# A graph network's convolutions: ScalarE makes the two casts of the message's split, and the receivers' one-hot moves in front of the first subtraction

## The diff under test

ScalarE's step gets a new first stage for step j - 5. It waits for R (`v_r`) and for the step whose matmuls have left that buffer of Rp, casts R to Rp0, waits for `rest` (`v_rest`), and casts rest to Rp1; each cast raises `a_part`. Its evacuation of psw and the store stand behind it as before. VectorE no longer casts and no longer drains in the split: R raises `v_r`, P follows it at once, then VectorE waits for the first `a_part` and subtracts, then waits for the second and subtracts again, which raises `v_msg`. The seven `Oh` of the step go through a new helper `expanded`, called with the full range at the place where they stood.

```diff
@@ -795,40 +796,36 @@
                         eng.reduce_sum(gt[k8][:, GA:G, :], own[:, :, :, :], axis=AX.X)
                         eng.drain()
-                    def message_parts(eng, k):
-                        eng.tensor_copy(Rp[k][:, :, 0, :], R[k][:, :, :])
-                        eng.drain()
-                        eng.tensor_tensor(rest[:, :, :], R[k][:, :, :], Rp[k][:, :, 0, :], ALU.subtract)
-                        eng.drain()
-                        eng.tensor_copy(Rp[k][:, :, 1, :], rest[:, :, :])
-                        eng.drain()
-                        return eng.tensor_tensor(Rp[k][:, :, 2, :], rest[:, :, :], Rp[k][:, :, 1, :], ALU.subtract)
+                    def expanded(h, t, first, end):
+                        for g in range(first, end):
+                            last = eng.tensor_scalar(Oh[t % 2][:, g, :], dl[h][:, t % 2 * XP * 128:(t % 2 + 1) * XP * 128],
+                                                     iog[:, g:g + 1], None, ALU.is_equal)
+                        return last
                     def step(j, i, b):
+                        k, k8 = (b - L_LN) % 2, (b - L_LN) % 8
+                        t = b - L_PT
+                        h = (t // 2) % 2
                         if stage(j, 0):
                             landed(eng, s_g, GA, i, b, 5)
                             eng.tensor_copy(ix[(b + 3) % 8][:, :], srcT[:, bass.ds((j + 3) * G, G)]).then_inc(v_ix.sem, 1)
                         if stage(j, L_PT):
-                            t = b - L_PT
-                            h = (t // 2) % 2
                             eng.wait_ge(s_dl[h].sem, (i * 2 + t // 4 + 1) * 16 + s_dl[h].base)
                             done(eng, p_u, j, L_PT + 2)
-                            for g in range(GN):
-                                last = eng.tensor_scalar(Oh[t % 2][:, g, :], dl[h][:, t % 2 * XP * 128:(t % 2 + 1) * XP * 128],
-                                                         iog[:, g:g + 1], None, ALU.is_equal)
-                            last.then_inc(v_pt.sem, 1)
+                            expanded(h, t, 0, GN).then_inc(v_pt.sem, 1)
                         if stage(j, L_LN):
-                            k, k8 = (b - L_LN) % 2, (b - L_LN) % 8
                             chosen(j, k, k8)
                             done(eng, p_seg, j, L_LN + 2)
                             landed(eng, s_g, GA, i, b, L_LN)
                             eng.tensor_tensor(R[k][:, :, :], gt[k8][:, :, :],
                                               bc(ew[:, bass.ds((j - L_LN) * G, G)].rearrange("p (s o) -> p s o", o=1), [128, G, FG]),
-                                              ALU.mult)
-                            eng.drain()
-                            message_parts(eng, k).then_inc(v_msg.sem, 1)
+                                              ALU.mult).then_inc(v_r.sem, 1)
                             onehot(eng, P[k], columns, j - L_LN).then_inc(v_p.sem, 1)
+                            halves(eng, a_part, j, L_LN, 1)
+                            eng.tensor_tensor(rest[:, :, :], R[k][:, :, :], Rp[k][:, :, 0, :], ALU.subtract).then_inc(v_rest.sem, 1)
+                            halves(eng, a_part, j, L_LN, 2)
+                            eng.tensor_tensor(Rp[k][:, :, 2, :], rest[:, :, :], Rp[k][:, :, 1, :], ALU.subtract).then_inc(v_msg.sem, 1)
                     drive(eng, step, L_LN)
                 def table_parts(eng):
@@ -849,6 +846,13 @@
                     warm(eng)
                     def step(j, i, b):
+                        if stage(j, L_LN):
+                            k = (b - L_LN) % 2
+                            done(eng, v_r, j, L_LN)
+                            done(eng, p_seg, j, L_LN + 2)
+                            eng.activation(Rp[k][:, :, 0, :], R[k][:, :, :], ACT.Copy).then_inc(a_part.sem, 1)
+                            done(eng, v_rest, j, L_LN)
+                            eng.activation(Rp[k][:, :, 1, :], rest[:, :, :], ACT.Copy).then_inc(a_part.sem, 1)
                         if stage(j, L_SEG):
                             k = (b - L_SEG) % 2
                             done(eng, p_seg, j, L_SEG)
@@ -892,8 +896,9 @@
                     drive(eng, step, L_SEG)
                 in_block(nc, {"gpsimd": pool, "vector": dve, "scalar": act, "tensor": pe, "sync": sp})
-                for m in (v_p, p_seg, a_seg, v_pt, v_msg, p_u, v_red):
+                for m in (v_p, p_seg, a_seg, v_pt, v_msg, p_u, v_red, v_r, v_rest):
                     m.passed(NIST)
+                a_part.passed(2 * NIST)
                 v_ix.passed(NIST + 3)
                 v_tab.passed(1)
                 for k in range(8):
```

More of the change, by code:

```diff
@@ L699, in build @@
         v_pt, p_rt, v_sum = [mark(f"e_{n}") for n in ("vpt", "prt", "vsum")]
+        v_r, v_rest, a_part = [mark(f"e_{n}") for n in ("vr", "vrest", "apart")]
         p_u, v_red, v_tab = [mark(f"e_{n}") for n in ("pu", "vred", "vtab")]
```

## The program it belongs to

```python
def _gcn_conv(x, row, col, edge_w, W, b, num_nodes):
    # loops appended to row, col, edge_w; deg and dis = deg ** -0.5 as usual
    norm = dis[r] * ew * dis[c]
    xw = x @ W.T
    msg = xw[r] * norm[:, None]
    out = jax.ops.segment_sum(msg, c, num_segments=num_nodes)
    return out + b
```

## Where the time went without the edit

| What | us |
|---|---|
| median of 3 runs | 14926.93 |
| lowest and highest run | 14926.06, 14927.07 |
| span of the profiled execution | 14918.7 |
| TensorE busy, matmuls (share of the span) | 12468.4 (84%) |
| VectorE busy | 10695.1 (72%) |
| GpSimd busy | 10587.7 (71%) |
| ScalarE busy | 2889.3 (19%) |

### Its profile

The page is one execution under the profiler, slowest core; times in us unless marked ns, Lnnn a source line. Parts: engine busy times, 40 slices in busy tenths (PEclk is TensorE's granted clock), DMA queues, the critical chain, the costliest instruction groups (busy, mean ns, idle before and its releaser), DMA issues. The chain is left out here.

```text
span 14918.7 us, 359971 instructions
## 1 busy us (share of the span) xinstructions
PE 12468.4 (84%) x110861; PEld 10534.1 (71%) x110861; DVE 10695.1 (72%) x31178; ACT 2889.3 (19%) x4769; POOL 10587.7 (71%) x11087
## 2 busy tenths in 40 slices
PE   3999999959999999699999999997687787877775
PEld 3999999949999999566666666665465566655653
DVE  7999999959999999777777777776655555555555
ACT  0000000000000000133333333333211111111112
POOL 5766666666666666577777777776677777777775
PEclk9999999979999999699999999998767767676676
DMA  3222222232222222255656656565455555555552
GB/s 108 50 49 49 48 48 49 49 68 48 49 49 48 48 49 48 61 169 173 177 173 174 175 173 176 173 175 159 116 146 143 145 142 145 146 142 145 142 145 62
DMA packets 1875633, 1652.83 MB, mean 111 GB/s; under 512 B 1263771, under 2 KB 1493887, under 8 KB 1874063
## 3 DMA queue, kind: packets, MB, share of 16 engines
q10 hardware_dynamic: 820104, 850.52, 17.2%
q1 hardware_dynamic: 699024, 520.30, 12.5%
q0 software_dynamic: 355872, 276.24, 10.9%
HBM read 1034.84 MB, written 622.36 MB: 111 GB/s over the span
## 5 line engine op out<-in xcount | busy, mean ns | idle before, releaser
L985 POOL DMA_INDIRECT s_gt<-ta_d,s_ix x6448 | 6116.7, 949 | 2096.6 <-issue 1944.6
L877 PE MATMUL pair<-g_part,g_Oh 128*128 128x224 bf16 x50778 | 5001.3, 259 | 600.3 <-DVE g_sel L789 413.0
L877 PEld LDWEIGHTS pair<-g_part,g_Oh 128*128 128x128 bf16 x50778 | 4814.4, 98 | 670.5 <-issue 559.9
L772 POOL DMA_INDIRECT g_gt<-ys_d,g_ix x2015 | 1932.9, 959 | 888.5 <-issue 510.1
L772 POOL DMA_INDIRECT g_gt<-xs_d,g_ix x2015 | 1935.1, 960 | 859.3 <-issue 546.1
L689 DVE TENSOR_TENSOR s_P<-psw,dlT 128x1024 f32<-128x1024 f32 x403 | 492.9, 1223 | 1558.1 <-PE psw L1184 1546.2
L818 DVE TENSOR_SCALAR g_Oh<-g_dl,iog 128x384 bf16<-128x384 f16 x5642 | 1484.6, 331 | 52.2 <-DMA g_dl<-hp_d 38.8
L856 ACT ACTIVATE g_sg<-psw 128x384 f32<-128x384 f32 x806 | 395.9, 491 | 5259.6 <-PE psw L889 5259.6
L1162 PE MATMUL pair<-ident,s_gt 128*128 128x128 f32 x3224 | 633.2, 331 | 924.0 <-DMA s_gt<-ta_d,s_ix 923.7
L1184 PEld LDWEIGHTS psw<-s_R,s_P 128*128 128x128 f32 x6448 | 1070.7, 250 | 345.1 <-issue 345.1
L1162 PEld LDWEIGHTS pair<-ident,s_gt 128*128 128x128 f32 x3224 | 449.0, 168 | 1056.0 <-issue 628.7
(11 more groups left out here) (335 smaller groups left out, 14992.4 us busy)
## 6 DMA issues: line engine op xcount, KB each, us to landing
s_dl<-dl_d SPq DMA_DIRECT2D x404, 512.0 KB
seg_d<-s_sg ACTq DMA_DIRECT2D x403, 512.0 KB
seg_d<-g_sg ACTq DMA_DIRECT2D x806, 192.0 KB
s_Bw<-tb_d ACTq DMA_DIRECT2D x3224, 48.0 KB
s_Bw<-tb_d SPq DMA_DIRECT2D x3224, 48.0 KB
s_gt<-ta_d,s_ix POOLq DMA_INDIRECT x6448
e_d<-s_rT ACTq DMA_DIRECT2D x403, 256.0 KB
s_z<-e_d ACTq DMA_DIRECT2D x403, 256.0 KB
```

The source lines that it names most:

```text
L772: eng.indirect_dma_start(out=gt[k][:, s, :], out_offset=None, in_=table[:, :], in_offset=bass.IndirectOffsetOnAxis(ap=ix[k][:, s:s + 1], a ...
L877: last = eng.matmul(near_out(k, t), Oh[k][:, g, 128 * t:128 * t + 128], part[n][:, g, :, :].rearrange("p f l -> p (f l)"), start=g == 0 an ...
L985: eng.indirect_dma_start(out=gt[k][:, s, :], out_offset=None, in_=ta_d[:, :], in_offset=bass.IndirectOffsetOnAxis(ap=ix[k][:, s:s + 1], ax ...
```

## Forecast, written ahead of the run

VectorE's in-order list was taken to bound both convolutions. The replaced part, 2.731 us, becomes 1.846 + 0.38 + 0.05 + 0.02 = 2.296; 395 x 2 x 0.435 = 344 us saved gives 14583 us, range 14455 to 14745.

## On the chip

New time over old: 0.974, so faster.

The changed kernel takes **14540.0 us** (median of 4 runs, 14534.2 to 14542.7) against 14927.0 of the kernel before beside it: ratio 0.974, 95% interval 0.9726 to 0.9754, 387 us less. The forecast was 14583 (14455 to 14745). The profiled span fell from 14918.7 to 14540.8 us, 378 us, and both convolutions share it.

A forecast was written before the change was run, and what follows sets the result against it.

The forecast's parts named there:

- VectorE is the pace: In both convolutions' loop, VectorE's in-order list of 18 operations sets the step, 6.906 and 6.944 us.
- The first cast hides, the second is exposed at X = 0.38: ScalarE's first cast lies under P; X, the second's round trip between the subtractions, costs 0.38 us a step.
- 1.846: VectorE's R, P and two subtractions after the change, less three overlaps of 0.083: 1.846 us a step.
- Registers 0.05: Register work before the next step's copy: zero if it fits, 0.18 us if not; 0.05 taken.
- Meetings 0.02: VectorE's operations, one-hots Oh included, lengthened beside gathers: from -0.10 to +0.19 us a step, 0.02 taken as added cost.
- The sum: The part from R to the next copy falls from 2.731 to 2.296 us, 0.435 a step, 344 us in all.
- the 8 steps at each start: About 8 first steps of each convolution are paced by TensorE at 6.24 us and win nothing.
- P's count in 500 to 3000 us: In the first convolution, the number of one-hots P would rise to about 386, a pace of 6.4 to 6.5 us.
- GpSimd's 6.32: GpSimd's five gathers cost 6.32 us a step, so at most 0.586 and 0.624 us a step can be won.
- GpSimd didn't take the pace: Rival for the convolutions' steps: GpSimd sets them at 6.32 to 6.40 us, giving 14449 or 14508 us; chance 0.14.
- the dear round trip: Rival at the second cast's handover: round trip of 0.55 to 0.80 us, giving 14698 to 14899 us; chance 0.15.
- the slower cases: Rival: handovers at 0.3 us each give 14978 us, a moved gather meeting at 0.94 gives 15310; chance 0.04.

The follow-up runs named there:

- (4): Changed kernel with ScalarE's first cast made in two operations of 64 columns: 14538.1 us, ratio 0.9729 to the kernel before.
- (5): Changed kernel with ScalarE's second cast made in two operations of 64 columns: 14607.0 us, ratio 0.976 to the kernel before.
- run 2: Changed kernel with the second cast back on VectorE between two drains, only the first on ScalarE: 14556.8 us, ratio 0.974 to the kernel before.
- (9): Kernel before with the convolutions' gathers left out, zeros in five of eight tiles: 14704.2 us, ratio 0.9854.
- run 6: Changed kernel with the last subtraction behind the next step's index copy and first two one-hots Oh: 14412.5 us, ratio 0.9629 to the kernel before.
- (3): Changed kernel with P in two halves, the second between the two subtractions: 14437.3 us, ratio 0.9661 to the kernel before.

## Afterwards

### Why the prediction was right

**VectorE is the pace.** Shown: what was taken off its list came off the step, what was added to ScalarE under cover (4) cost nothing, what was added in the gap (5) cost its length within a fifth.

**The first cast hides, the second is exposed at X = 0.38.** The gap is 0.376 us, signals of 0.03 as in the earlier trace rows, the cast 0.309 for 0.300. What I didn't draw from my own numbers is run 2: drain, cast and drain cost VectorE 0.073 + 0.227 + 0.073 = 0.373. Half of the change is worth next to nothing (2). From the traces, by the starts of VectorE's operations, the part from R to the next copy took 2.731 us before, as the prediction has it, and 2.272 after, where it has 1.846 + 0.38 + 0.05 = 2.276. The gain is the first cast and its two drains (0.37 us), the 0.08 by which one more pair of operations overlaps, and fewer meetings, less the back edge and a longer copy (0.04 each).

**Registers 0.05.** The copy's idle time is 14.7 us in 43 waits, 0.34 each, 0.04 a step. The size was right by luck: I weighed nothing against 0.18 in every step, and it is nothing in seven steps and 0.34 in the eighth, at the loop's back edge, which P used to cover.

**Meetings 0.02, the term with the wrong sign.** The one-hots Oh fell from 331 ns (585.3 us in 318 steps, 1.84 us a step, in the kernel before over the same 2200 us) to 324 ns, 607.5 / 341 = 1.78 us; the copy rose from 162 to 194 ns. Together -0.03 instead of +0.02. That gathers lengthen VectorE's operations was right (9) and so were the bounds; that the one-hots would meet more of them was not. The rule of the Trainium skill ("SBUF — State Buffer", section "Who interferes with whom"), taken at its word, would have put 0.94 us on a moved meeting. That VectorE's one-hots and casts and GpSimd's gathers hold each other up agrees with run 9; that one is shut out for the other's whole instruction does not agree with its size, which was at most 0.26 us (an Oh of 566 ns where its median is 310, a copy of 426 where it is 167).

**The sum.** 0.435 us a step predicted, 0.454 and 0.473 measured: 366 us in 790 steps in place of 344. The rest comes in good part from the 8 steps at each start that I put at nothing, which was wrong. Counted from one message's last subtraction to the next, the first 8 steps of the kernel before took 6.73 us each (6.77 in the second convolution): TensorE ran at 6.24 there, but VectorE's list already gave the time. In the changed kernel they took 6.25 and 6.20, so these steps won 0.48 and 0.57 us each, and by 500 us the changed kernel had begun 37 one-hots P and the kernel before 34. In all, the two convolutions' 402 steps each won 186 and 194 us, together 380; outside them the changed kernel lost 2.

**Two statements of the prediction that the traces don't bear out.** P's count in 500 to 3000 us could not rise to 386, because the changed kernel's first convolution ends at 2855 us; the pace is what holds. And GpSimd's 6.32 was no bound: run 6 went through the first convolution at 2510.8 / 402 = 6.25 us a step.

**The other rivals.** GpSimd didn't take the pace (25 waits for the message are left in the stretch), but it is what runs 3 and 6 met next in the first convolution. Neither the dear round trip nor the slower cases occurred. ScalarE's evacuation behind the casts hurt nobody: TensorE waited for it twice in the stretch from 500 to 2900 us, 5.9 us in all.

### What to carry to other kernels

An operation given to an idle engine shortens an in-order list only if something else on that list covers the round trip: the price of a handover here was the helper's own duration plus 0.06 us, and without a cover that was as dear, within 0.02 us, as doing the cast at home between two drains. So look first for independent work to put between the halves of a chain; the same move with the last subtraction shifted under the next step's one-hots gave another 135 us. And read every engine's unheld pace before: TensorE's told where the gain would end (6.24 us), to the hundredth. GpSimd's didn't, since an engine with work in reserve may be slower than the step for a while.

### What the hardware showed that was not expected

- A gather by GpSimd (0.94 us) beside VectorE's one-hots, casts or copy lengthens them by up to 0.26 us, or is itself lengthened, to 1.05 us in the kernel before and 1.11 in the changed one. In the kernel before that cost about three quarters of 218 us, without a semaphore between the two operations in the program.
- How long such a meeting is goes by when VectorE's operation starts. In the kernel before (500 to 2700 us), the 245 second casts that began about 0.4 us after a gather took 227 ns on average, the 53 that began about 0.6 us after it 425 ns, the 5 at 0.7 us 296 ns. By these rows, starting 0.2 us earlier spares a cast 0.2 us. Without gathers (9) none took over 229 ns.
- A buffer lead is a reserve that is spent: in run 6 TensorE's 6.24 us outran GpSimd's 6.31 for some 175 steps without a wait. At the start GpSimd's last gather for a message ended 19 us before VectorE took it up (R); from step 180 on it was 6 us, and VectorE waited. In the second convolution GpSimd started with some 40 us, and 20 were left at the end. The lead that was lost in the first was paid back between the convolutions, by 26 us.
- The loop's back edge costs VectorE 0.34 us (once in eight steps) where a short operation that had to wait stands in front of it, 0.22 where a short one without a wait does (3), and nothing behind one of 1.2 us.
